# An NF4 dequantising stage rebuilt: seven of fifteen thresholds by ScalarE, matmuls in 64x64 tiles

## The diff under test

The loop is written anew. In units 1 to 10 seven of the fifteen masks come from ScalarE's Sign (-1 or 1, so a step is half as large and a constant is added with the scaling), eight from VectorE. Each sum is built from 64x64 tiles: four matmuls of 512 columns for w1 and w2 and four of 256 for w3, which place the two halves of the rows side by side, so that the block maxima are moved by small DMAs to match. VectorE scales the sums, in one operation for w1 and w2 and one for w3, and takes the low parts of the transposed weights; GpSimd keeps the normalising and the low parts of h. The scaled weights go back through fp32 transposes. The sum of the residual is made in pieces by GpSimd during the attention. Output sums 0 and 1 run inside the loop. The step tables are searched again with another scale; a step has one or two fp16 parts. Mask buffers: five for VectorE and four for ScalarE, where there were eight. Where the new lines below replace old ones, the old ones stand in the listing above.

```diff
-WS0 = 122.02900695800781
+WS0 = 78.63308715820312
...
+SIGNS = [0, 1, 3, 5, 7, 10, 12]
+ZERO = NF4.index(0.0)
...
+SIGN_LINES = [sign_line(NF4_BOUNDS[k]) for k in SIGNS]
+SIGN_SUM = sum(sum(NF4_STEPS[k][1]) for k in SIGNS)
+MASKS = [k for k in range(len(NF4_BOUNDS)) if k not in SIGNS]
+STEPS = [k for pair in zip(MASKS, SIGNS) for k in pair][:9] + [MASKS[5], SIGNS[4], MASKS[6], SIGNS[5], MASKS[7], SIGNS[6]]
...
+            def sign(self, act, unit, i, n, signs):
+                made = unit.masks(i - 1)[1] + n
+                if n == 0:
+                    act.wait_ge(unit.s_vn, 2 * (i + 1))
+                if made >= len(signs):
+                    act.wait_ge(unit.s_used_sign, made - len(signs) + 1)
+                act.activation(signs[made % len(signs)], unit.vn[i % 2][:, :], ACT.Sign, scale=SIGN_LINES[n][0],
+                               bias=self.offset[:, n:n + 1]).then_inc(unit.s_sign, 1)
+            def accumulate(self, pe, unit, i, at, over, signs):
+                k, last = STEPS[at], len(STEPS) - 1
+                if i and k in SIGNS:
+                    made = unit.masks(i - 1)[1] + SIGNS.index(k)
+                    mask = signs[made % len(signs)]
+                    pe.wait_ge(unit.s_sign, made + 1)
+                    used = unit.s_used_sign
+                else:
+                    made = unit.masks(i - 1)[0] + MASKS.index(k) if i else at
+                    mask = over[(made - len(STEPS) if i else made) % len(over)]
+                    pe.wait_ge(unit.s_over, made + 1)
+                    used = unit.s_used
+                first = sum(len(values) for _, values in NF4_STEPS[:k])
+                count = len(NF4_STEPS[k][1])
+                for part in range(count):
+                    ends = dict(start=(at == 0 and part == 0), stop=(at == last and part == count - 1))
+                    for a, j in ((0, 0), (1, 1), (0, 1), (1, 0)):
+                        half = slice(64 * a, 64 * a + 64)
+                        prod = pe.matmul(bank[a][64 * j:64 * j + 64, :], self.diag[half, first + part, :], mask[half, j * D:(j + 1) * D], **ends)
+                    if ends["stop"]:
+                        prod.then_inc(unit.s_acc12, 1)
+                    for a, j in ((0, 0), (1, 1), (0, 1), (1, 0)):
+                        half = slice(64 * a, 64 * a + 64)
+                        prod = pe.matmul(bank[2 + a][64 * j:64 * j + 64, 0:D // 2], self.diag[half, first + part, :],
+                                         mask[half, 2 * D + j * D // 2:2 * D + (j + 1) * D // 2], **ends)
+                prod.then_inc(used, 1)
...
+            U = w12_in.UNIT
+            NBUF, NSIGN = 5, 4
...
-                dq = sb(ctx, "nf_dq", [P, U])
-                dq12_hi, dq12_lo = [sb(ctx, f"nf_dq12_{k}", [P, 2 * D], F16) for k in ("hi", "lo")]
+                signs = [sb(ctx, f"nf_sign{i}", [P, U], F16)[:, :] for i in range(NSIGN)]
+                dq12, dq3 = sb(ctx, "nf_dq12", [P, 2, D]), sb(ctx, "nf_dq3", [P, 2, 2, P])
...
-                            pool.tensor_tensor(xres[:, m, :], xres[:, m, :], ao0[:, m, :], ALU.add).then_inc(s_x1, 1)
                         for i in range(1, HT0 + 2):
-                            if i <= HT0:
-                                split12(i - 1)
                                 w12_in.normalise(pool, i + 1, w3_in)
                                 h_low(i - 2)
...
+                        def scaled12(i):
+                            dve.wait_ge(s_acc12, i + 1)
+                            dve.wait_ge(w12_in.s_am, 64 * (i + 1))
+                            wait(dve, s_tp12, 2 * i)
+                            am = am12o[i % 2][:, :, :].rearrange("p a b -> p (a b)").unsqueeze(2).to_broadcast([P, 2 * D // BS, BS])
+                            dve.scalar_tensor_tensor(out=dq12[:, :, :].rearrange("p a (b c) -> p (a b) c", c=BS),
+                                                     in0=score[0][:, :, :].rearrange("p a (b c) -> p (a b) c", c=BS),
+                                                     scalar=SIGN_SUM if i else 0.0, in1=am, op0=ALU.add, op1=ALU.mult).then_inc(s_dq12, 1)
+                        def scaled3(i):
+                            if i == 0:
+                                dve.wait_ge(w12_in.s_used, w12_in.masks(0)[0])
+                                dve.wait_ge(w3_in.s_o, 128)
+                            else:
+                                dve.wait_ge(w12_in.s_used_sign, w12_in.masks(i)[1])
+                            wait(dve, s_tp3, i)
+                            am = am3o[:, i, :, :, :].rearrange("p i r g -> p i (r g)").unsqueeze(3).to_broadcast([P, 2, 2 * P // G32, G32])
+                            dve.scalar_tensor_tensor(out=dq3[:, :, :, :].rearrange("p i r (g c) -> p i (r g) c", c=G32),
+                                                     in0=score[1][:, :, 0:D // 2].rearrange("p i (b c) -> p i b c", c=G32),
+                                                     scalar=SIGN_SUM if i else 0.0, in1=am, op0=ALU.add, op1=ALU.mult).then_inc(s_dq3, 1)
+                        def weights_low(i, a):
+                            dve.wait_ge(s_whi, 2 * i + a + 1)
+                            w = w12p[i % 2][a]
+                            flat = lambda part: w[:, part, :, :].rearrange("p k n -> p (k n)")
+                            dve.tensor_tensor(flat(1), W12_T(i, a)[:, :], flat(0), ALU.subtract).then_inc(s_wlo, 1)
...
+                        dve.tensor_tensor(xres[:, :, (NG - 1) * P:], xres[:, :, (NG - 1) * P:], ao0[:, :, (NG - 1) * P:], ALU.add).then_inc(s_x1, 1)
+                        dve.wait_ge(s_x1, 1)
+                        for m in range(QT):
+                            norm1.stats(dve, [m])
                         for i in range(1, HT0 + 2):
+                            new, old, older = i < HT0, i <= HT0, i >= 2
+                            small = itertools.chain(w12_in.bound(dve, 0) if i == 1 else (), w12_in.prepare(dve, i + 1) if i + 1 < HT0 else (),
+                                                    w12_in.bound(dve, i) if new else ())
+                            def mask(n):
+                                if new:
+                                    code.compare(dve, w12_in, i, n, over)
+                            def some(n):
+                                for _ in itertools.islice(small, n):
+                                    pass
+                            mask(0)
+                            if i == 1:
+                                norm1.apply(dve, 0)
+                                norm1.apply(dve, 1)
+                            if old:
+                                scaled12(i - 1)
+                            mask(1)
+                            if i == 1:
+                                norm1.apply(dve, 2)
+                                norm1.apply(dve, 3)
+                            if old:
+                                scaled3(i - 1)
+                            mask(2)
+                            if i == 1:
+                                some(5)
+                                norm1.low(dve, 0, NORM_T(0))
+                                norm1.low(dve, 1, NORM_T(1))
+                            some(2)
+                            mask(3)
+                            some(1)
+                            if i == 1:
+                                norm1.low(dve, 2, NORM_T(2))
+                                norm1.low(dve, 3, NORM_T(3))
+                            if older:
+                                product(i - 2)
+                            some(1)
+                            mask(4)
+                            some(2)
+                            mask(5)
+                            some(1)
+                            if old:
+                                down_low(i - 1)
+                            mask(6)
+                            some(1)
+                            if old:
+                                weights_low(i - 1, 0)
+                            some(1)
+                            mask(7)
+                            if old:
+                                weights_low(i - 1, 1)
+                            some(None)
...
+                            to = DOWN_T(i)[:, :].rearrange("p (r j i q) -> p r j i q", r=2, j=2, i=2)
+                            for half in range(2):
+                                for r in range(2):
+                                    tr = pe.transpose(to[:, r, :, half, :], dq3[:, half, r, :], ident[:, :])
                             tr.then_inc(s_tp3, 1)
                         def back(i, a):
+                            pe.wait_ge(s_dq12, i + 1)
                             wait(pe, *((s_h, i), (s_lo3, i + 1))[a])
+                            to = W12_T(i, a)
+                            for k in range(DT):
+                                tr = pe.transpose(to[:, k * P:(k + 1) * P], dq12[:, a, k * P:(k + 1) * P], ident[:, :])
...
+                        def sums(i, steps):
+                            if i < HT0:
```

(156 more changed lines are left out.)

231 lines of the change are left out of this document (69 added, 162 removed).

## The computation

```python
def nf4_quant_dequant(w):
    flat = w.reshape(-1, 64)
    absmax = jnp.max(jnp.abs(flat), axis=1, keepdims=True)
    normalized = flat / jnp.where(absmax == 0, 1.0, absmax)
    bounds = (NF4_CODE[:-1] + NF4_CODE[1:]) * 0.5
    idx = jnp.searchsorted(bounds, normalized)
    return (NF4_CODE[idx] * absmax).reshape(shape)
dq1, dq2, dq3 = (nf4_quant_dequant(w) for w in (w1, w2, w3))   # (1376, 512) x2, (512, 1376)
h = jax.nn.silu(jnp.einsum('bsd,hd->bsh', x, dq1)) * jnp.einsum('bsd,hd->bsh', x, dq2)
return jnp.einsum('bsh,dh->bsd', h, dq3)

x = x + _L0_attn_ref(_layernorm(x), ...)      # x: (4, 512, 512)
x = x + _L0_ffn_ref(_layernorm(x), w1, w2, w3)
x = x + _L1_attn_ref(_layernorm(x), ...)
x = x + _L1_ffn_ref(_layernorm(x), ...)
```

## The kernel as it stood

| | before |
|---|---|
| time, median of 3 runs | 628.39 us (627.32 to 637.95) |
| the profiled execution, its time | 627.01 us |
| its span on the slowest core | 625.2 us |
| TensorE busy | 481.9 us, 77% |
| VectorE busy | 460.8 us, 74% |
| ScalarE busy | 267.9 us, 43% |
| GpSimd busy | 204.0 us, 33% |

### One profiled run, no edit

One profiled execution on the slowest core, in us unless ns is written; L12 is line 12 of the kernel. 1 busy time (PEld: TensorE's weight loads), 2 busy tenths in 40 slices (PEclk: granted clock), 3 DMA queues, 4 the chain that ended last, 5 costly groups with the idle time before them and its releaser, 6 DMA issues. The chain is left out here.

```text
span 625.2 us, 9111 instructions; the slowest of 8 cores (617.9 to 625.2 us)
## 1 busy us (share of the span) xinstructions
PE 481.9 (77%) x3427; PEld 229.1 (37%) x3427; DVE 460.8 (74%) x734; ACT 267.9 (43%) x648; POOL 204.0 (33%) x202
## 2 busy tenths in 40 slices
PE   2595768879369778878977889997653776859997
PEld 1252323323223333333433335453422444424544
DVE  6237887875699999999999993164358798546566
ACT  3223445444607535734553576322346555611110
POOL 3601224263623244234324432100527963400000
PEclk9998578779579999899899989999865777869999
DMA  8632000000100010011010001010635433000000
GB/s 251 223 67 79 11 2 2 3 2 1 67 27 8 34 35 21 14 34 35 0 36 0 1 0 52 1 50 2 226 120 171 174 117 102 4 2 0 1 18 17
DMA packets 19691, 31.38 MB, mean 50 GB/s; under 512 B 3392, under 2 KB 9152, under 8 KB 19392
## 3 DMA queue, kind: packets, MB, share of 16 engines
q1 hardware_dynamic: 18640, 30.11, 15.1%
q10 hardware_dynamic: 1008, 0.69, 0.5%
HBM read 26.63 MB, written 0.52 MB: 43 GB/s over the span
## 5 line engine op out<-in xcount | busy, mean ns | idle before, releaser
L1076 DVE TENSOR_SCALAR nf_over<-nf_vn 128x1536 f16<-128x1536 f32 x150 | 166.5, 1142 | 0.0
L1086 PE MATMUL score<-nf_over,nf_diag 128*128 128x512 f16 x450 | 117.6, 399 | 29.5 <-DVE nf_over L1076 26.2
L622 ACT ACTIVATE a_PT<-score 128x1024 f32<-128x1024 f32 (+2 forms) x80 | 64.6, 810 | 80.6 <-PE score L811 54.5
L645 DVE TENSOR_REDUCE a_Mx<-score 128x2 f32<-128x256 f32 (+2 forms) x96 | 79.8, 860 | 23.0 <-PE score L783 22.5
L1086 PEld LDWEIGHTS score<-nf_over,nf_diag 128*128 128x128 f16 x450 | 41.0, 102 | 92.6 <-DVE nf_over L1076 46.1
L811 PE MATMUL score<-a_Qst,a_Kst 50*128 50x128 f16 (+5 forms) x256 | 34.4, 313 | 44.8 <-DVE a_Mx L645 21.1
L1164 POOL TENSOR_TENSOR nf_dq_lo<-nf_dq,nf_dq_hi 128x1024 f16<-128x1024 f32 x11 | 26.2, 2380 | 93.8 <-ACT nf_dq_hi L1357 93.8
L535 POOL TENSOR_SCALAR_AFFINE_SELECT a_PT<-a_PT 128x256 f32<-128x256 f32 x64 | 27.9, 453 | 64.0 <-ACT a_PT L622 63.6
L797 PE MATMUL score<-a_Kst,a_Qst 48*128 48x128 f16 (+2 forms) x192 | 34.8, 368 | 12.9 <-DMA a_Qst<-a_qs 8.3
L827 PE MATMUL turn<-a_PT,a_V 128*32 128x128 f32 (+5 forms) x512 | 42.5, 446 | 1.3 <-DVE a_msp L655 1.1
L1352 ACT ACTIVATE nf_dq<-score,nf_am 128x64 f32<-128x64 f32 x176 | 37.3, 363 | 4.1 <-PE score L1086 2.2
(11 more groups left out here) (218 smaller groups left out, 1010.0 us busy)
## 6 DMA issues: line engine op xcount, KB each, us to landing
nf_raw<-in_w SPq DMA_DIRECT2D x11, 512.0 KB, 3.6
dq_unit<-in_w SPq DMA_DIRECT2D x5, 1024.0 KB, 7.8
nf_w<-in_w SPq DMA_DIRECT2D x1, 2816.0 KB, 16.9
w_raw<-in_wqkv SPq DMA_DIRECT2D x4, 512.0 KB, 9.1
xres<-in_w SPq DMA_DIRECT2D x2, 1024.0 KB, 6.0
ao<-in_w SPq DMA_DIRECT2D x2, 1024.0 KB, 7.0
nf_vn<-in_wqkv SPq DMA_DIRECT2D x4, 384.0 KB, 3.0
a_Qst<-a_qs SPq DMA_DIRECT2D x21, 64.0 KB, 2.6
```

The costliest lines, as they stand in the source:

```text
L622: act.activation(PT[hh][:, :, chunk_at[c]:chunk_at[c] + chunk_n[c]], score[pair_of["T", s, hh, c]][:, :, 0:chunk_n[c]], ACT.Exp, scale=sca ...
L645: dve.tensor_reduce(Mx[:, u, :, e, qt], score[pair_of["S", g, hh, t]][:, :, s_at[qt]:s_at[qt] + KEYS * (qt + 1)], AX.X, ALU.max).then_inc( ...
L1076: dve.tensor_scalar(over[n % len(over)], unit.vn[i % 2][:, :], NF4_BOUNDS[k], NF4_STEPS[k][0], ALU.is_le if k < NF4.index(0.0) else ALU.is ...
L1086: prod = pe.matmul(self.bank(i, c)[:, :], self.diag[:, at + part, :], over[n % len(over)][:, c * 512:(c + 1) * 512], start=(k == 0 and par ...
```

## Measured

Run time went down by 8.8%.

| | before | after |
|---|---|---|
| time, median | 632.14 us (4 runs, 627.32 to 637.95) | 580.12 us (4 runs, 574.02 to 622.80) |
| ratio | | 0.912, 95% interval 0.8955 to 0.9286 |
| profiled execution, its span | 627.01, 625.2 us | 576.14, 574.1 us |

The kernel is 9% faster.

The account below looks back on a forecast made before the run. The prediction took VectorE to bound the rounds, before at 21 us and after at 17. From 628 us it took 40 (rounds), 5 (ahead of them) and 7 (tail), added 2 for coupling: 578 us, range 562 to 600.

Parts of the forecast that it names:

- VectorE limits the rounds before.: In the ten rounds after the first block of rows, VectorE is busy 206.4 of 210 us; TensorE waits for its masks.
- VectorE falls by 4 us a round, to 17, and remains the limit.: Rounds: VectorE needs about 4 us less, 17 instead of 21, with the other engines under it.
- the added ones, priced at 3.9 us: VectorE in a round: scaling 1536 sums and two 512-column subtractions, five pieces of about 776 ns, 3.9 us.
- the standing still behind GpSimd: VectorE's compares, lengthened beside GpSimd's long operations, should come nearer their 947 ns median as one 2380 ns subtraction goes.
- 8.7 us less and not 8.0: Rounds: giving seven compares to ScalarE takes 8.0 us from VectorE.
- TensorE's sums shrink if the tiles overlap, and fit.: Rounds: TensorE's sums shrink if four 64x64 tiles overlap; even two parts a sign then fit. Otherwise TensorE limits at about 26 us.
- ScalarE stays under the others, at at most 1.6 us a Sign.: Rounds: seven Signs of at most 1.6 us, 11 us, about 14 with ScalarE's other work, under VectorE's 17.
- 40 us from the rounds.: Ten rounds: about 4 us less each, 40 us together.
- 5 us ahead of the rounds, because ScalarE's 32 scalings no longer stand before the normalised rows.: Outside the rounds: ScalarE's first 32 scalings no longer stand ahead of the normalised rows, about 5 us saved.
- 7 us from the tail.: Tail, where TensorE is busy 53.2 of 54 us: one or two output sums leave it, about 7 us saved.
- The 2 us for coupling: Whole kernel: 2 us added against the savings for coupling of the engines' orders.

## Review

### Why the prediction was right, and where a step of it was not

The forecast was 578 us, in 562 to 600; measured were 574.02 and 576.14 us, and 580.12 as the median of all four runs; the ratio is 0.912 (0.8955 to 0.9286).

The main cause: the stage had two engines near its pace, and the change relieved both. VectorE gave seven of fifteen compares to ScalarE, and TensorE's sums went to 64x64 tiles, four of which run side by side. A round of the stage, the work on one unit of 128 hidden rows, fell from 21.76 to 16.14 us. Each half alone gives nothing: with the sums on tiles that let only two run side by side the round took 22.51 us and the kernel 640.81; with all compares back on VectorE and the small tiles kept, 21.79 and 633.66 us. The kernel before took between 627 and 640 us over all its runs.

Step by step:

- *VectorE limits the rounds before.* Right: it was busy 206.4 of 210 us there.
- *VectorE falls by 4 us a round, to 17, and remains the limit.* This step failed. Its busy time fell to 14.5 us a round (108.06 of 120 us, times 16.14), and TensorE, 118.85 of 120 us busy, now sets the round. The small operations were sized well: the added ones, priced at 3.9 us, measured 1224 + 684 + 691 + 679 ns = 3.3 us. What was left out of the sum, though its cause was named, was the standing still behind GpSimd: eight compares of 1050 ns are 8.4 us where 15 of 1142 were 17.1, 8.7 us less and not 8.0, and the squares of the block maxima, 1861 ns before because they stood behind a GpSimd operation, take 466, 1.4 us less. 8.7 + 1.4 - 3.3 = 6.8 us, and VectorE's busy time fell by 6.9 (from 206.4 of 210 us, times 21.76, which is 21.4).
- *TensorE's sums shrink if the tiles overlap, and fit.* The overlap is right: four small matmuls of 512 columns took 0.41 us together. That TensorE stays below VectorE was wrong. It was never added up; 20 parts (two fp16 parts for five of the seven Sign steps), 24 matmuls of the hidden products, fp32 transposes, six output matmuls and 14 changes of tile shape at about 0.1 us make 16.0 us, against 16.14 measured. That limit lies only 0.9 us under the forecast 17, so the number was nearly right for the wrong engine, which is luck.
- *ScalarE stays under the others, at at most 1.6 us a Sign.* Right: 1567 ns each, 98.54 of 120 us busy.
- *40 us from the rounds.* That the rounds would give most of the gain was right, the size a little small: 46.9 us over ten rounds. The eight in the middle gave 46.5 us (175.4 to 128.9), 5.8 each where 4 were forecast; the first became 2.8 us longer, as it now holds the normalised rows too (16.9 to 19.7), and the last 3.2 us shorter (16.1 to 12.9).
- *5 us ahead of the rounds, because ScalarE's 32 scalings no longer stand before the normalised rows.* Measured 6.5, but this cause was wrong. Before, the rows waited for GpSimd's four sums of the residual (158.91 to 163.84 us), while ScalarE was through with its scalings just as the first transposed block came (there at 166.09 us, taken at 166.13). The change moves the sum of the residual into the attention. Of the 6.5 us, 2.4 lie inside the attention (its last division ended at 156.16 instead of 158.59 us; why is open) and 4.1 behind it, which fits the moved sum, though no run moved it alone.
- *7 us from the tail.* Mis-sized: it measured 1.0. The output sums ended 14 us earlier relative to the last sum (31.3 us behind it instead of 45.4, both from the traces), but the new order put all four next inputs behind them, where TensorE waits and its granted clock fell to 0.67 (it was 1.00 from 378 to 432 us before); a 128*64 matmul of the next input took 971 ns instead of 618. With one next input moved back between the output sums the stretch was 4.7 us shorter and the runs took 569.21 to 571.90 us.

The forecast added up -40 - 5 - 7 + 2 = -50 us. The traces have -46.9 - 6.5 - 1.0, and +3.3 in the untouched rest, which is scatter: -51.1. The 2 us for coupling were not measured apart. The excess in the rounds and the shortfall in the tail nearly cancelled, so it is in part luck that the sum came so near.

How much each engine has in hand after the change was measured by small steps. With five of the 20 parts left out (1.65 us of TensorE's work a round) the round fell by 0.79 us, to 15.35; why no more stays open. With one more VectorE operation of 1.21 us it grew by 0.85 us, to 16.99, with VectorE 99.5% busy. That is VectorE's idle time used up, 1.6 us a round, by an operation that cost 2.4 us: it shifted the squares (466 to 1486 ns) and compares (1044 to 1102 ns) so that they stood longer behind GpSimd.

### What to carry to other kernels

When one engine is at 98% and the next at 82%, price the change for both and take the larger; an added-up round for the second engine would have shown the new limit. Where two engines limit a loop in turn, a change to one of them measures as nothing, and that is no proof that it is worthless. Price a new operation with what its place in the order does to its neighbours: here 1.21 us of work cost 2.4. Time moved out of a tail can come back if the order behind it loses its overlap, and then the clock can fall as well.

### What the runs showed of the hardware

- A VectorE operation with 16 elements a partition took 1.86 us when it started under a GpSimd tensor operation: it ended with it (246.05 and 246.02 us). In another order of the same work it took 466 ns in the mean.
- Four 64x64 matmuls of 512 columns run in 0.41 us, four tiles of 128x64 only in pairs (a part every 0.65 us and a round of 22.51 us). A change between tiles of 64x64 and 128x128 costs about 0.1 us (a pitch of 0.31 instead of 0.22 us, and of 0.21 instead of 0.11).
- ScalarE's Sign among Silu and Copy needed no table load of its own: the kernel has four loads (1283 ns each) before and after.
- An engine that was busy 90% of a round of 16.14 us could be filled to 99.5%, but one more operation of 1.21 us added 2.4 us to its busy time, because others then stood behind GpSimd, and 0.85 us to the round.
